# Four routing sides of 16 graphs in place of three, with new tile windows, in a four-layer graph-attention and mixture-of-experts kernel

**Profiler page.** One profiled execution on the slowest core, in us unless ns is written; L12 is line 12 of the kernel. 1 busy time (PEld: TensorE's weight loads), 2 busy tenths in 40 slices (PEclk: granted clock), 3 DMA queues, 4 the chain that ended last, 5 costly groups with the idle time before them and its releaser, 6 DMA issues. The chain is left out here.

```text
span 2162.0 us, 43161 instructions
## 1 busy us (share of the span) xinstructions
PE 1589.7 (74%) x12105; PEld 1464.6 (68%) x12129; DVE 1276.8 (59%) x5212; ACT 1169.9 (54%) x3524; POOL 1118.7 (52%) x1044
## 2 busy tenths in 40 slices
PE   4667877799749968889488696997599777870650
PEld 3556777688648857778487685897499676770650
DVE  5888664775635445757666566457466688551321
ACT  3545556566636655556365564675467575650430
POOL 2155342365565135663766766533662477646326
PEclk8778889899869988999699898999799898895785
DMA  6112211232233253332334523323332543443422
GB/s 195 49 40 89 79 59 54 75 118 84 84 98 89 73 168 97 104 95 77 93 96 133 160 88 102 114 87 92 94 115 85 152 127 97 138 131 95 127 84 83
DMA packets 257114, 217.37 MB, mean 101 GB/s; under 512 B 38633, under 2 KB 210290, under 8 KB 256882
## 3 DMA queue, kind: packets, MB, share of 16 engines
q1 hardware_dynamic: 216690, 134.86, 21.0%
q0 software_dynamic: 28672, 58.78, 9.0%
q10 hardware_dynamic: 11520, 20.98, 2.6%
HBM read 120.64 MB, written 93.85 MB: 99 GB/s over the span
## 5 line engine op out<-in xcount | busy, mean ns | idle before, releaser
L902 ACT ACTIVATE sb_x_hT<-hid,sb_wall 128x128 f32<-128x128 f32 x1872 | 543.7, 377 | 468.2 <-PE hid L856 464.4
L469 POOL DMA_INDIRECT routed_rows<-sb_send,sb_slot x448 | 468.0, 1045 | 406.6 <-DVE sb_slot L458 268.2
L486 POOL DMA_INDIRECT sb_yin<-expert_rows,sb_slot_y x448 | 448.8, 1002 | 334.1 <-DMA expert_rows<-sb_x_y 200.3
L868 PE MATMUL xy<-sb_wall,sb_x_hT 128*128 x3744 | 535.2, 284 | 56.1 <-ACT sb_x_hT L902 36.5
L856 PE MATMUL hid<-sb_x_xT,sb_x_w 128*128 128x128 f32 x3744 | 538.2, 286 | 38.5 <-DVE sb_x_w L928 28.2
L868 PEld LDWEIGHTS xy<-sb_wall,sb_x_hT 128*128 128x128 f32 x3744 | 474.7, 196 | 77.9 <-issue 76.2
L856 PEld LDWEIGHTS hid<-sb_x_xT,sb_x_w 128*128 128x128 f32 x3744 | 487.8, 201 | 49.2 <-ACT sb_x_xT L895 31.5
L928 DVE COPY sb_x_w<-sb_wall 128x512 f32 (+1 forms) x544 | 225.0, 418 | 443.0 <-PE hid L856 400.6
L846 PE MATMUL xy<-sb_const,sb_x_row 128*128 128x128 f32 x544 | 92.1, 297 | 149.8 <-DMA sb_x_row<-routed_rows 149.7
L935 DVE TENSOR_TENSOR sb_x_y<-xy,sb_b 128x128 f32<-128x128 f32 x544 | 120.6, 283 | 98.6 <-PE xy L868 97.5
L895 ACT ACTIVATE sb_x_xT<-xy 128x512 f32<-128x512 f32 x136 | 83.7, 615 | 171.8 <-PE xy L846 96.4
(11 more groups left out here) (246 smaller groups left out, 2561.2 us busy)
## 6 DMA issues: line engine op xcount, KB each, us to landing
sb_x_row<-routed_rows SPq DMA_DIRECT2D x544, 64.0 KB
expert_rows<-sb_x_y SPq DMA_DIRECT2D x136, 256.0 KB, 2.4
sb_adj<-adj SPq DMA_DIRECT2D x64, 256.0 KB, 3.5
residual<-sb_xw ACTq DMA_DIRECT2D x64, 256.0 KB, 2.0
sb_xin<-residual SPq DMA_DIRECT2D x64, 256.0 KB, 3.6
sb_wall<-F_w SPq DMA_DIRECT2D x48, 256.0 KB
routed_rows<-sb_pad SPq DMA_DIRECT2D x120, 64.0 KB, 1.7
routed_rows<-sb_send,sb_slot POOLq DMA_INDIRECT x448
```

Of the source, the lines that this page charges most:

```text
L469: g.indirect_dma_start(R.xbuf[T.side], bass.IndirectOffsetOnAxis(ap=R.slot[:, c, n:n + 1], axis=0), R.send[u][:, j, :], None).then_inc(S[f ...
L486: g.indirect_dma_start(y[:, j, c, :], None, R.ybuf[k % 2][T.side][0:TILES[k][T.side] * P, :], bass.IndirectOffsetOnAxis(ap=R.slot_y[:, c, ...
L868: last = pe.matmul(y, X.hT[n % 2][:, c * P:(c + 1) * P], R.wall[:, bass.ds(e * Y.WB + (Y.H + c * P), P)], start=(c == 0), stop=(c == Y.NC ...
L902: last = a.activation(X.hT[n % 2][:, cs], X.hid[n % 2][:, cs], func, bias=R.wall[:, bass.ds(e * Y.WB + (Y.WC + c), 1)])
```

**Timings so far.**

| | before |
|---|---|
| median of 3 runs | 2164.83 us (2161.02 to 2168.41) |
| profiled execution: its own time, its span | 2163.8 us, 2162.0 us |
| TensorE matmul busy | 1589.7 us (74%) |
| TensorE weight load busy | 1464.6 us (68%) |
| VectorE busy | 1276.8 us (59%) |
| ScalarE busy | 1169.9 us (54%) |
| GpSimd busy | 1118.7 us (52%) |
| DMA queues, share of 16 engines | 21.0% + 9.0% + 2.6% |
| mean granted TensorE clock, share of full | 0.869 |

**Computes.**

```python
def layer(x, adj, k):
    x = x + gnn[k](layernorm(x), adj)        # attention inside each graph of 128 nodes, masked by adj
    t = layernorm(x)
    logits = t @ Wg[k] + bg[k]               # 8 experts; TOPK = 2, 1, 2, 2 of them are taken per token
    y = sum(w_e * (act(t @ W1[k][e] + b1[k][e]) @ W2[k][e] + b2[k][e]) for e in top(logits))
    return x + y                             # hidden size 512, 512, 512, 256; the order of tokens matters
                                             # to layer 1 only (an expert takes at most 1280 tokens)
```

**Modification.**

`SIDE` splits the 8 halves of a layer 2, 2, 2, 2 in place of 2, 3, 3. All tables by side follow from it (`FIRST`, `LAST`, buffers, plans, streams). The tile streams get new windows, the reload of expert weights goes from slot 12.45 to 12.88, the pieces of `Finish` get new places, and in the later layers GpSimd issues a half's gathers before its masks (gathers stay at 0.5 slot ahead; masks go from 0.65 to 0.3 ahead).

By the kernel's formula the fixed tile counts of the streams become:

| | layers 0, 2, 3 | layer 1 | all |
|---|---|---|---|
| before | 40 + 56 + 56 = 152 | 24 + 32 + 32 = 88 | 544 |
| after | 4 x 40 = 160 | 4 x 24 = 96 | 576 |

```diff
-SIDE = [0, 0, 1, 1, 1, 2, 2, 2]
+SIDE = [0, 0, 1, 1, 2, 2, 3, 3]
 SIDES = max(SIDE) + 1
 FIRST = [SIDE.index(s) for s in range(SIDES)]
 LAST = [HALVES - 1 - SIDE[::-1].index(s) for s in range(SIDES)]
...
-WINDOWS = [[(4.35, 6.9), (7.35, 9.4), (10.35, 12.4)]] + [[(4.85, 6.9), (7.35, 9.4), (10.35, 12.4)]] * 2 + [[(4.85, 6.9), (7.35, 9.2), (10.3, 12.2)]]
-RELOAD = 12.45
-
-FINISH = [(31.65, 32.0), (32.1, 32.9), (33.3, 33.6), (33.95, 34.25), (34.3, 34.6), (36.3, 36.6), (36.65, 36.95), (37.0, 37.3)]
+WINDOWS = [[(4.7, 6.85), (6.9, 8.9), (8.95, 10.95), (11.0, 12.85)]] + [[(5.1, 6.85), (6.9, 8.9), (8.95, 10.95), (11.0, 12.85)]] * 2 + \
+    [[(5.1, 6.85), (6.9, 8.3), (8.75, 9.8), (10.3, 11.9)]]
+RELOAD = 12.88
+GATHER = 0.5
+
+FINISH = [(31.05, 32.0), (31.5, 32.9), (32.4, 33.05), (33.0, 33.4), (33.95, 34.3), (34.25, 34.6), (35.95, 36.2), (36.3, 36.55)]
...
     def pool(self, g):
         S, T, R = self.S, self.T, self.R
-        yield T.h - 0.65
+        yield T.h - GATHER
+        gather_pool(g, S, T, R)
+        yield T.h - 0.3
         self.masks(g)
-        yield T.h - 0.5
-        gather_pool(g, S, T, R)
         yield T.h - 0.2
         self.cleaned(g)
```

**After the run.** The kernel now needs 1.1% more time.

| | before | after |
|---|---|---|
| median | 2162.93 us (4 runs) | 2185.66 us (2182.36 to 2194.92, 4 runs) |
| ratio, 95% interval | | 1.0109 (1.0071 to 1.0148) |
| profiled execution: its own time, its span | 2163.8 us, 2162.0 us | 2182.4 us, 2180.5 us |
| TensorE busy | 1589.7 us | 1652.0 us |
| TensorE idle (span less busy) | 572.3 us | 528.5 us |

A forecast was written before the change was run, and what follows sets the result against it. The prediction took the kernel as bound by turns, TensorE nearly full in tile streams and almost without tiles between them. Layers 0 to 2 minus 16, layer 3 and end minus 70: minus 86, 9 given back, 2088 us; range 2035 to 2150.

The forecast's parts named there:

- Plus 59 us for 24 more tiles in layers 0 to 2: Layers 0 to 2: 24 added padding tiles at 2.45 us of TensorE time each, plus 59 us.
- Minus 75 us because the stretches without tiles fill: Layers 0 to 2: nearly tile-free stretches between streams, some 45 us a layer, fill and save 25 us each, minus 75.
- GpSimd's wait for stored tiles goes, off the path: Layers 0 to 2: GpSimd's 200.3 us of waiting for stored tiles mostly goes, but lies mostly off the path.
- Layer 3 up to its last tile: minus 50 us: Layer 3: fewer tiles before the empty stretch, minus 22; third side's tiles fill it, minus 6; shorter last stream, minus 22.
- Behind the last tile: minus 20 us: After the last tile store: two halves gathered and stored instead of three, 16 gathers less at 1.25 us, minus 20 us.
- Plus 9 us for weight reloads, because less other work stands beside them: Weight reloads: their gap shrinks from 0.45 to 0.25 slot, so 9 us of the gain is given back.
- The strongest way to slower: Spreading tiles only slows attention, 59 us stay whole, reloads cost 10 us a layer, end brings 42: 2212 us; slower 0.14.

**Why the prediction was wrong.**

The prediction said 2088 us, clearly faster; measured were 2185.7 us, 1.1% slower. The main cause of the outcome is the 32 padding tiles that the fourth side brings. With 32 more padding tiles in the three-sided kernel and nothing else of the change, it took 2214.0 us, 50 us more than before. With 32 tiles left out of the second streams of the four-sided kernel (their rows are then not computed) it took 2141.7 us, 44 us less than the 2185.7 us of the change. With 32 left out of each layer's last stream instead it took 2162.1 us, 24 us less; even this smallest price is as large as the whole loss of 23 us. The four sides themselves, at equal tiles, are worth 25 to 28 us by the first two pairs (2166.8 to 2141.7, measured side by side, with 544 tiles; 2214.0 to 2185.7 with 576), but only about 2 us by the third. So the sum is about plus 50 less 25.

The traces split it by place. From the start to the store of the residual of layer 3's fourth half, where all tiles of layers 0 to 2 are done and none of layer 3's is begun, the change takes 41 us longer; from there to the last tile's store 1 us less; behind it 22 us less.

- **Plus 59 us for 24 more tiles in layers 0 to 2.** Right in kind and somewhat too high: up to that mark TensorE was 51 us busier than before. With the padding tiles alone, in the three-sided kernel, it was 38 us busier there.
- **Minus 75 us because the stretches without tiles fill.** This is the step that failed. TensorE's idle time up to that mark fell by 10 us, from 368.9 to 358.7. The prediction counted the idle time of the empty stretches and took the full ones as given. The stretches did fill, and the wait for tiles' rows fell from 88.8 to 55.5 us; but the same mixed work has 20 tiles a slot in place of 27 beside it, and the waits between the tiles grew: for the attention's normalized rows by 27 us, for the tiles' transposed rows by 12 us. With the tiles put close together again in the same four-sided kernel, and the empty stretches back in part, the time did not rise but fell by 13 us, to 2172.5 us. So layers 0 to 2 gave +41 us where the prediction had -16.
- **GpSimd's wait for stored tiles goes, off the path.** Right that it goes: it fell from 200.3 to 69.9 us. No run takes this wait alone. With GpSimd's new order of gathers and masks undone the kernel took 2180.4 us, which the intervals don't separate from the change.
- **Layer 3 up to its last tile: minus 50 us.** It gave 1. This step failed too: TensorE was 11 us busier there, as 8 more tiles ask for, and 12 us less idle, not 60. The prediction filled the empty stretch of 60 us with the third side's 40 tiles and did not look at what the engines do in it: the last half's routing, and final additions that wait on VectorE for 16 gathers at 1.25 us each. TensorE waited 40.5 us for weight copies from layer 3 on, where it had waited 22.0 us before. With the final gathers of one half and the additions of three halves placed later the kernel took 2159.6 us, 26 us less than the change, and that wait was 4.4 us. The Trainium skill ("Trainium Architecture — The Big Picture", Inside one NeuronCore) says that each engine has its own instruction stream and that engines synchronize only through semaphores. The trace agrees: weight copies that stood behind such an addition in VectorE's stream started only when the addition had its gathers, and TensorE stood still for 17.5 us.
- **Behind the last tile: minus 20 us.** Right: 73.8 to 51.9 us, 22 us, 32 gathers in place of 48. On the price of such calls the Trainium skill ("DMA: Bandwidth & Descriptors", SWDGE vs HWDGE vs iDMA) says that for DMAs issued from GpSimd its processor computes the descriptors in software. The trace shows only that each call keeps GpSimd busy for 0.95 us and that the next one starts 0.3 us later, not what GpSimd does in that time.
- **Plus 9 us for weight reloads, because less other work stands beside them.** It came, and was larger: TensorE waited for the first rows of layers 1, 2 and 3 for 10.4, 7.1 and 3.4 us before and for 14.3, 14.6 and 7.9 us after, 16 us more (part of the idle time counted above). The reload itself took no longer: from a layer's last store to the next layer's first row load it was 18.2, 18.2 and 12.5 us before and 17.2, 17.4 and 12.8 us after.
- **The strongest way to slower** had the mechanism that came true (spreading the tiles only slows the other work and the padding tiles stay whole), at 2212 us and a chance of 0.14. It came out too high: it had 89 us for layers 0 to 2 with their reloads, where 41 were measured, and 42 us gained from layer 3 on, where 23 were.

What stays open: why tiles in the last stream of a layer cost half as much as elsewhere, and whether the spreading itself costs the 13 us or the later starts of the streams bring them.

**What to carry to other kernels.**

Where an engine has stretches of low load between stretches of high load, spreading the load evenly does not by itself remove idle time: compare the idle time summed up to the same instruction in both programs, not the look of the empty stretch, and choose an instruction before which both programs have done the same work. Splitting a routed batch adds fixed padding per part, so count it first and price it at what the main engine takes. And before work is moved into a gap, list what each in-order engine still does there: an addition that waits for a gather holds up all that was placed behind it.

**What the runs showed of the hardware that was not expected.**

The granted clock of TensorE rose with the fuller stretches (mean 0.869 to 0.889; in the 30 us at 1050 us from 0.59 to 0.86, with 52 down-matmul instructions in place of 8), but no run isolates what that is worth in time. Between 570 and 630 us, an almost empty stretch before, the clock was 0.72 and 0.50, and after the change 1.00 and 0.91. At the residual store of the next layer's fourth half, with all tiles of layer 0 done in both, the changed kernel was still 13 us behind (790.6 and 803.2 us).
